# A fold's slices with two k tiles per row, and its first evictions ahead of the squares

## The diff under test

In ScalarE's program the eight squares of chunk 0 and the high parts of its sums stand behind the evictions of the eight banks (`it == 3`), where they stood ahead of them. In DRAM, the rows of `dw_ok` and `dw_d1`, from which the slices are read, hold two k tiles side by side, so that a slice of two tiles reads 8 KB and 4 KB in one piece per partition where it read twice 4 KB and twice 2 KB. The host prepares the arrays so, and no other instruction differs.

```diff
@@ -52,9 +53,9 @@
     d_bias = nc.dram_tensor("bias", [P, 96], F32, kind="ExternalInput").ap()
     d_nw = nc.dram_tensor("nw", [P, DK], F32, kind="ExternalInput").ap()
     d_ob = nc.dram_tensor("ob", [P, DK], F32, kind="ExternalInput").ap()
-    dw_d1 = nc.dram_tensor("dw_d1", [IK, P, 4 * P], F32, kind="ExternalInput").ap()
+    dw_d1 = nc.dram_tensor("dw_d1", [IK // 2, P, 2 * 4 * P], F32, kind="ExternalInput").ap()
     dw_d = nc.dram_tensor("dw_d", [IK - 4, P, UNIT], F32, kind="ExternalInput").ap()
-    dw_ok = nc.dram_tensor("dw_ok", [IK, P, DM], F32, kind="ExternalInput").ap()
+    dw_ok = nc.dram_tensor("dw_ok", [IK // 2, P, 2 * DM], F32, kind="ExternalInput").ap()
     dw_o = nc.dram_tensor("dw_o", [DK, P, UNIT], F32, kind="ExternalInput").ap()
     dw_a = nc.dram_tensor("dw_a", [16, P, UNIT], F32, kind="ExternalInput").ap()
     dw_b = nc.dram_tensor("dw_b", [32, P, UNIT], F32, kind="ExternalInput").ap()
@@ -634,10 +635,6 @@
                 s_.wait_ge(m, 16)
             s_.activation(s_a[:], s_bias[:, 80:96], AF.Sigmoid, scale=-1.0).then_inc(a_a, 1)
             s_.activation(s_db[:, :, 0], s_bias[:, 64:80], AF.Identity).then_inc(a_db, 1)
-            for f in range(DK):
-                s_.wait_ge(m_xs[0][f], 16)
-                square(0, s_x[:, 0], f)
-            high_parts(0)
 
             for it in range(IK):
                 for h in range(2):
@@ -647,7 +644,12 @@
                     s_.activation(od_v[:, 4 * h:4 * h + 4, it],
                                   src[:].rearrange("p (m j) -> p m j", m=4),
                                   AF.Identity).then_inc(a_fold, 1)
-                if it == 5:
+                if it == 3:
+                    for f in range(DK):
+                        s_.wait_ge(m_xs[0][f], 16)
+                        square(0, s_x[:, 0], f)
+                    high_parts(0)
+                elif it == 5:
                     inv_std(0)
                     inv_rms(0)
                 elif it == 6:
@@ -767,10 +769,11 @@
                     g.dma_start(cw_n[i - 32], dw_n[i - 32]).then_inc(m_cn[(i - 32) // 4], 16)
 
             for (k0, nk), m in zip(SLICES, m_f):
-                g.dma_start(o_v[:, k0:k0 + nk],
-                            dw_ok[k0:k0 + nk].rearrange("k p c -> p k c")).then_inc(m, 16)
-                g.dma_start(d1_v[:, k0:k0 + nk],
-                            dw_d1[k0:k0 + nk].rearrange("k p c -> p k c")).then_inc(m, 16)
+                i = k0 % 2
+                g.dma_start(o_v[:, k0:k0 + nk].rearrange("p k m -> p (k m)"),
+                            dw_ok[k0 // 2, :, DM * i:DM * (i + nk)]).then_inc(m, 16)
+                g.dma_start(d1_v[:, k0:k0 + nk].rearrange("p k i -> p (k i)"),
+                            dw_d1[k0 // 2, :, 4 * P * i:4 * P * (i + nk)]).then_inc(m, 16)
             for it in range(4, IK):
                 load(it, dw_d[it - 4])
             for j in range(16):
@@ -917,9 +920,11 @@
 
     d_w = np.asarray(inputs["L0_attn_d_w"], f32)
     out = dict(
-        dw_d1=asc(d_w[:, :4 * P].reshape(IK, P, 4 * P)),
+        dw_d1=asc(d_w[:, :4 * P].reshape(IK // 2, 2, P, 4 * P).transpose(0, 2, 1, 3)
+                  .reshape(IK // 2, P, 2 * 4 * P)),
         dw_d=asc(units(d_w)[4:]),
-        dw_ok=asc(w("out_w").reshape(IK, P, DM)),
+        dw_ok=asc(w("out_w").reshape(IK // 2, 2, P, DM).transpose(0, 2, 1, 3)
+                  .reshape(IK // 2, P, 2 * DM)),
         dw_o=asc(units(w("out_w"))),
         dw_a=asc(units2(w("in_w"), w("gate_w"))),
         dw_b=asc(np.stack([units(w("b_w")), units(w("c_w"))], axis=1).reshape(32, P, UNIT)),
```

## The computation

```python
x = x + attn(layernorm(x))
x = x + ffn(layernorm(x))

# attn
xn = z * rsqrt(mean(z * z) + 1e-6) * norm_w
u = (xn @ in_w.T + in_b) * sigmoid(xn @ gate_w.T + gate_b)     # 1024 -> 2048
b = u @ b_w.T + b_b; c = u @ c_w.T + c_b; d = u @ d_w.T + d_b   # 2048 -> 2048
h[t] = a * h[t-1] + b[t]                                       # a = exp(-softplus(a_log))
return z + (c * h + d) @ out_w.T + out_b                       # z: attn's input
# ffn, HIDDEN = 3072, weights int32 / 127
return (silu(z @ w_gate.T) * (z @ w_up.T)) @ w_down.T
```

## The kernel as it stood

| | us |
|---|---|
| time, median of 3 runs | 2937.41 |
| the three runs | 2936.25, 2937.41, 3170.76 |
| the profiled execution's own time | 2937.28 |
| span of its slowest core (core 4) | 2935.8 |
| spans of the other cores | 2927.6 to 2935.0 |
| TensorE busy, matmuls | 2885.6 (98%) |
| VectorE busy | 1056.8 (36%) |
| ScalarE busy | 478.3 (16%) |
| mean of one matmul of 128x512 | 0.379 |

### Its profile

One profiled execution on the slowest core, in us unless ns is written; L12 is line 12 of the kernel. 1 busy time (PEld: TensorE's weight loads), 2 busy tenths in 40 slices (PEclk: granted clock), 3 DMA queues, 4 the chain that ended last, 5 costly groups with the idle time before them and its releaser, 6 DMA issues.

```text
span 2935.8 us, 36362 instructions; the slowest of 8 cores (2927.6 to 2935.8 us)
## 1 busy us (share of the span) xinstructions
PE 2885.6 (98%) x13237; PEld 1313.5 (45%) x13504; DVE 1056.8 (36%) x1550; ACT 478.3 (16%) x732; POOL 122.7 (4%) x230
## 2 busy tenths in 40 slices
PE   5999999999999999999999999999999999999999
PEld 2444444444444444444444444444444444444444
DVE  1632332445342333254552233244534233325211
ACT  1311010121211101022211110012131211102110
POOL 2111110000010000000100000000100000000000
PEclk9999999999999999999999999999999999999999
DMA  9999996995552222344643222244554222234452
GB/s 173 178 192 187 189 188 193 193 228 198 184 180 79 79 72 80 129 159 156 206 168 123 80 73 78 98 153 158 184 175 144 79 77 75 79 137 158 156 180 102
DMA packets 115405, 419.79 MB, mean 143 GB/s; under 512 B 14176, under 2 KB 16224, under 8 KB 114528
## 3 DMA queue, kind: packets, MB, share of 16 engines
q1 hardware_dynamic: 92480, 329.35, 33.0%
q0 software_dynamic: 22752, 88.09, 17.7%
HBM read 432.07 MB, written 69.21 MB: 171 GB/s over the span
## 4 chain that ended last, share of the span: by engine, by line
PE 97%; DMA 2%; issue 1%; POOL 0%; SPq 0%; DVE 0%; ACT 0%; DVEq 0%; ACTq 0%; POOLq 0%
PE pb L314 30%; PE pb L349 22%; PE pb L300 15%; PE pb L367 11%; PE pb L333 7%; PE pb L326 7%; PE pb L270 3%; DMA s_x<-x 1%; DMA s_w<-dw_d 1%; PE pb L251 0%; PE pb L250 0%; POOL s_u L770 0%; SPq L825 0%; PE pb L284 0%; POOL s_w L772 0%
## 5 line engine op out<-in xcount | busy, mean ns | idle before, releaser
L314 PE MATMUL pb<-s_u,s_w 128*128 128x512 bf16 x4014 | 880.4, 379 | 4.3
L349 PE MATMUL pb<-s_xn,s_w 128*128 128x512 bf16 x3010 | 661.9, 379 | 3.3
L314 PEld LDWEIGHTS pb<-s_u,s_w 128*128 128x128 bf16 x4096 | 400.8, 98 | 483.3
L349 PEld LDWEIGHTS pb<-s_xn,s_w 128*128 128x128 bf16 x3072 | 300.6, 98 | 362.4
L300 PE MATMUL pb<-s_xn,s_w 128*128 128x512 bf16 x2007 | 440.5, 379 | 2.2
L367 PE MATMUL pb<-s_u,s_w 128*128 128x512 bf16 x1506 | 331.6, 379 | 1.6
L300 PEld LDWEIGHTS pb<-s_xn,s_w 128*128 128x128 bf16 x2048 | 200.4, 98 | 241.6
L515 DVE TENSOR_TENSOR_SCAN s_hs<-s_a,s_h,s_gb 128x512 f32<-128x512 f32 x128 | 164.4, 1284 | 345.2 <-ACT s_gb L680 345.2
L553 DVE SCALAR_TENSOR_TENSOR s_u<-pb,s_gb 128x512 bf16<-128x512 f32 x192 | 132.5, 691 | 380.6 <-PE pb L349 346.4
L367 PEld LDWEIGHTS pb<-s_u,s_w 128*128 128x128 bf16 x1536 | 150.3, 98 | 181.2
L333 PE MATMUL pb<-s_y,s_w 128*128 128x512 bf16 x1004 | 230.1, 379 | 1.1
(11 more groups left out here) (64 smaller groups left out, 975.0 us busy)
## 6 DMA issues: line engine op xcount, KB each, us to landing
s_w<-cw_f SPq DMA_DIRECT2D x192, 512.0 KB, 4.0
s_w<-cw_o SPq DMA_DIRECT2D x128, 512.0 KB, 4.6
s_w<-cw_n SPq DMA_DIRECT2D x96, 512.0 KB, 3.3
s_w<-cw_b SPq DMA_DIRECT2D x96, 512.0 KB, 3.2
s_w<-cw_a SPq DMA_DIRECT2D x48, 512.0 KB, 4.0
s_w<-dw_b POOLq DMA_DIRECT2D x32, 512.0 KB, 27.6
cw_b<-s_w SPq DMA_DIRECT2D x32, 512.0 KB, 44.5
y<-s_x POOLq DMA_DIRECT2D x56, 256.0 KB, 3.4
```

What stands on the lines that cost most here:

```text
L314: mm = t.matmul(bank(b, i)[:], s_w[:, n % NS, k], u_v[:, s, k], start=k == 0, stop=k == IK - 1)
L349: mm = t.matmul(bank(b, i)[:], s_w[:, n % NS, 8 * i + k], s_xn[:, s, k], start=k == 0, stop=k == DK - 1)
```

## A guess before measuring

TensorE, busy for 98% of the span, was taken as the bound, so only idle stretches could be won. The order's 4.4 us and the rows' 1.5 us gave 2937.4 - 5.9 = 2931.5 us, range 2927.5 to 2935.5.

## On the chip

About level: a run takes 0.16% more time than it did.

The kernel after the change takes 2941.9 us, where the kernel before takes 2937.41 us (medians): a ratio of 1.0016 with a 95% interval of 1.0008 to 1.0023. It is slower by 0.16%, some 4.5 us. In some executions of either kernel one die or both show a lower clock and a time some per cent longer; every ratio here leaves these out, while the medians in us are of all executions. The profiled execution's slowest core is again core 4, with a span of 2940.4 us against 2935.8.

The account below looks back on a forecast made before the run.

Parts of the forecast that it names:

- Moved ahead of the squares, each eviction can follow its bank: End of the fold, core 4: evictions run during the last slice, TensorE resumes within about 0.5 us, 7 us won.
- 4.4 us for the kernel: First statistics on the slowest core: start at 78.0 us (core 1) against 82.4 (core 4), a gain of 4.4 us.
- TensorE waits 1 us at the first statistics: Core 4, chunk 0: sums ready 15.2 us after the last slice, TensorE there after 14.4; 8 us net remain.
- Longer rows make slices cheaper: Slice loads of the fold: 102 ns per KB against 90 with 4 KB rows; perhaps 1.5 us remain for the end.
- Behind the fold TensorE has no gap, so the start passes through: From the fold to the kernel's end: the 5.9 us won at the start come off the whole time.
- The way to the other side: At the statistics: x lands later still, TensorE's clock falls, the 6 us come back, 2938 us; no separate chance given.

## Review

### Why the prediction was wrong

I forecast 2931.5 us, 5.9 us less than before; the kernel took 2941.9, 4.5 us more. The direction was wrong, not only the size.

**The main cause.** x of chunk 1 lands too late for its statistics, because the long weight rows take DMA time from x: chunk 0's x is slowed beside the slices, and chunk 1's stands behind it in the same queue. In 5 us beside the slices (46 to 51) the weight queue and the x queue of the kernel before moved 307 and 304 packets, and x got 0.55 MB; after the change they moved 195 and 192, and x got 0.35 MB. Chunk 1's last square came at 108.87 us instead of 99.22, TensorE stood for 10.5 us before the second statistics, and all it had won was gone. With the long rows alone the kernel was 0.45% slower (ratio 1.0045), with the new order alone it was level (0.9997), and with both parts but x asked for three slices earlier it was level too (0.9992). The share explains some 3.5 us of the 9.65 directly (98% of x landed at 95.0 us instead of 91.4); that the last few packets come later still goes with the rows too, since the order alone does not show it (last square at 97.92 us), but how the rows do it is not shown.

**"Moved ahead of the squares, each eviction can follow its bank": right.** TensorE went on without idling on core 4 and 64 matmuls kept the higher clock, 13.98 us for 15.7. With the order alone it waited 0.30 us.

**"4.4 us for the kernel", the worth of the order on the slowest core: right at its place, gone at the end.** With the order alone the last of the eight cores started its first statistics at 77.40 us, where it was 82.21: 4.8 us. Its first matmul behind the fold started at 154.32 us at the latest, where it was 157.62: 3.3 us.

**"TensorE waits 1 us at the first statistics": right in kind.** With the order alone it waited nothing. With both parts it waited 0.37 us on core 4 and 2.3 to 7.8 us on the others, in part because they came to it earlier, and because x of chunk 0 was late too (squared at 69.81 us, 62.85 before).

**"Longer rows make slices cheaper", worth 1.5 us: the step that failed.** Alone the rows cost 13 us (ratio 1.0045), and on top of the order some 5.6 us (0.9997 to 1.0016). I compared 102 ns per KB (103 by the rows' own numbers) of the slices' short rows with 90 ns per KB of the units' rows, and took the difference for the doing of the rows' length. But the two stretches differed in more than row length: in the second the x queue ran beside. With the queue alone, long rows moved 3.21 MB in 19 us and short ones 3.27. The slices did end earlier, at the latest 58.8 us where it was 62.8, but at x's cost and not by cheaper packets. The equal packet counts were in the trace of the kernel before; I read the weight queue's row of that stretch and not the x queue's beside it.

**"Behind the fold TensorE has no gap, so the start passes through": the second step that failed.** No gap does not mean slack. Before, the second statistics had their sums some 8 us ahead of TensorE, and 9 us of earlier arrival and 10 us of later x came out of that. Even without the late x the gain does not pass: with the order alone the second statistics started at 103.45 us instead of 110.70 on core 4, and the ratio was 0.9997, since TensorE then waited for weights of the output product: 4.8 us on core 4 and 4.5 us on core 0, which ended last. The kernel before had no such wait. With four casts (loads of feed-forward weights that GpSimd's queue converts to bf16) moved out of the output product the waits were gone and the ratio was 0.9979, while the same casts moved in the kernel before gave 1.0004.

**The sum on core 4.** TensorE starts the second statistics 1.44 us later (112.14 - 110.70). From there to the first matmul of the main part it needs 48.95 us (161.09 - 112.14) where it needed 46.92 (157.62 - 110.70), 2.03 us more, mostly at the lower clock after the wait. Then comes a wait of 0.97 us for an output weight. Together this is 4.4 us of the span's 4.6. The other cores show the same: their first matmul of the main part starts at 158.9 to 161.2 us, at 149.5 to 157.6 before, and from there to the end they need 2778.1 to 2778.5 us, 2778.1 to 2778.2 before.

**The way to the other side.** I had named a late x that holds TensorE until its clock falls, at 2938 us. That is the mechanism, but I gave no cause for a late x, and did not see that the change itself makes it late, for both chunks. The forecast went against it, and by the cost it was 4 us short.

### What to carry to other kernels

In this kernel, where two DMA queues were busy at once, the length of a row set how the time was shared: lengthening the rows of one queue slowed the other, though the first gained nothing when alone. Before giving a bulk transfer longer rows, find what is loaded beside it and who waits for that. And when one engine is moved ahead, ask for each later wait how many microseconds in hand it had; an unbroken busy engine says only that this is not negative.

### What the runs showed of the hardware

I had not expected the DMA engines to share so evenly by packets, at every row length tried here. With two queues busy the counts from 46 to 51 us were 307 to 304 and 195 to 192; with three they were 195, 194 and 194. A packet in these counts is one row as it lands: 2 KB for x; for the slices 1 and 2 KB before and 2 and 4 KB after. Over the whole span the weight queue moves 20960 packets where it moved 22752; the 1792 fewer are 7 slices by 2 loads by 128 partitions. Where chunk 1's x had a queue to itself, its 1024 rows of 2 KB made 1152 packets with 2.10 MB, so one in nine is a small one beside the rows.

The Trainium skill, page "DMA: Bandwidth & Descriptors", section "Queues, rings and completion order", says that each DMA engine goes round the queue rows it has work for and switches at packet boundaries. The counts of three queues agree. The same section has an engine drain some 9 to 17 descriptors of one queue before it switches; the trace can't show how rows are grouped into such turns, but x's share fell as the weights' rows grew, which a turn of a fixed number of bytes would not give.

The granted clock of TensorE fell to the lower of its two levels after waits: on core 4 of the kernel after it was 0.50 of 2.4 GHz at the statistics behind 10.51 us of idling (0.63 us a matmul), and 1.00 at those behind 0.37 us (0.38 us a matmul). With the order alone, 16 matmuls behind a wait of 2.02 us took 5.30 us, where others took 3.62.

Left open: whether the casts of feed-forward weights, which run beside the output product, delay its weights by their turns at the DMA engines or by memory traffic. Moving four of them away cut the weights' time to land from 32.6 to 9.1 us, and took both away at once. Open too is why TensorE waits for these weights when it comes earlier and did not in the kernel before, where they took 27.0 us to land; and what makes the tail of x.
